# Pairs of scan states added on GpSimd ahead of the summing matmul, and the instance norm moved into the slice before

### Which function is being tuned?

```python
def step(h, abc):                      # the scan, for every channel d and state s
    a_t, b_t, c_t = abc                # exp(delta*A), delta*u*B, C
    h = a_t * h + b_t
    y = jnp.einsum('bds,bs->bd', h, c_t)   # summed over the 16 states
    return (h, y)
...
m = fused.mean(axis=(2, 3), keepdims=True)
v = fused.var(axis=(2, 3), keepdims=True)
normed = (fused - m) * jax.lax.rsqrt(v + EPS)
return x + normed
...
return (x - mu) * jax.lax.rsqrt(var + EPS) * g + b      # layer norm of layers 2 and 3
y = y @ proj_w + proj_b                                 # layer 3
```

### What was edited?

Of the 24 steps of a piece, `n_added` (spread evenly) have their two states added by GpSimd, in place, and summed by one identity matmul in place of two. `n_added` is 7, 24, 0, 24, 24 and 8 in the six slices of an image, and 0 in the opening.

```diff
+    added = [n for n in range(N) if (n + 1) * n_added // N > n * n_added // N]
...
+        def states_added(n):
+            pool.wait_ge(times_c, n + 1)
+            nc.gpsimd.tensor_tensor(k.hw[:, n % 3, 0, :], k.hw[:, n % 3, 0, :], k.hw[:, n % 3, 1, :],
+                                    ALU.add).then_inc(paired, 1)
+
         for n in range(N):
             yield (n + .5) / END
+            if n - 1 in added:
+                states_added(n - 1)
...
             pool.wait_ge(scanned, 2 * n + 2)
             nc.gpsimd.tensor_copy(k.state[:, m * NS + 2 * p:m * NS + 2 * p + 2], k.hw[:, n % 3, :, TT - 1]).then_inc(kept, 1)
+        if N - 1 in added:
+            yield 1
+            states_added(N - 1)
 
     def tensor(pe):
...
-            pe.wait_ge(times_c, n + 1)
-            for sub in range(2):
+            if n in added:
+                pe.wait_ge(paired, added.index(n) + 1)
+            else:
+                pe.wait_ge(times_c, n + 1)
+            for sub in range(1 if n in added else 2):
                 last = nc.tensor.matmul(piece.acc[m][:, 0:TT], k.t["ident"][:], k.hw[:, n % 3, sub, :],
```

```diff
+def instance_norm(k, ended, ready):
...
+        yield INSTANCE[0]
+        sp.wait_ge(ended.stored, 16)
+        after(sp, ready, "channels")
         sp.dma_start(fused, k.d["fused"]).then_inc(loaded, 16)
...
+            yield INSTANCE[1] + (INSTANCE[2] - INSTANCE[1]) * n / 14
+            if n == 0:
+                dve.wait_ge(loaded, 16)
+                after(dve, ready, "normed")
+            c.inc(nc.vector.bn_stats(k.st[:, n * 6:n * 6 + 6], fused[:, mo, q * Q:q * Q + Q]))
...
+        if n == NT - 1 and scanned is not None:
+            pieces.append(instance_norm(k, ps[NT - 1], ready))
```

Two biases are folded into matmuls: that of the first layer norm of layer 2 as a further row under `xn` against a further row of `row_f`, and that of the projection as a row of ones under the projection's input. The VectorE passes that added them go:

```diff
-                dve.wait_ge(scaled, j + 1)
-                nc.vector.tensor_tensor(part, part, row(b, 6), ALU.add).then_inc(shifted, 1)
...
-        norm_3=lambda first, end: layer_norm(k, ready, k.xT, k.xn, windows=k.cw, add_bias=PROJ_B, store=k.d["resid"]),
+        norm_3=lambda first, end: layer_norm(k, ready, k.xT, k.xn, windows=k.cw, store=k.d["resid"]),
...
-                             k.xn[:, 2 * n:2 * n + 2, :].rearrange("p w c -> p (w c)"), start=True, stop=True).then_inc(mm, 1)
+                             k.bias_below_xn[:, 2 * n:2 * n + 2, :].rearrange("p w c -> p (w c)"), start=True, stop=True).then_inc(mm, 1)
```

The order of the merged programs is set anew, and one group of the depthwise convolution goes to TensorE in slice 3 as well as in slice 0:

```diff
-SHARES = ((9.6, 24.8, 6.9, 34.6, 34.8, 0),
-          (0, 100, 0.2),
-          (1.3, 26.6, 20, 18.1, 36.8, 0),
-          (2.8, 48.3, 10.6, 15.4, 41.8, 0.9),
-          (2.1, 149.9, 19, 0),
-          (0, 14, 97.7, 2.8))
-LAG = (0.035, 0.003, 0.026, 0.04, 0.059, 0.006)
-BEND = (0.21, 0, 0.21, -0.32, -0.06, 0.37)
...
+SHARES = ((12, 20.3, 14.5, 30.7, 34.8, 0),
+          (0, 100, 0),
+          (1.3, 26.6, 21.2, 11.4, 36.8, 2.4),
+          (2.4, 48.3, 10.6, 13.5, 41.8, 1.6),
+          (0.1, 122.3, 45.1, 2.8),
+          (0, 14, 129.1, 4.7))
+LAG = (0.039, -0.006, 0.044, 0.043, 0.076, 0.007)
+BEND = (0.29, -0.02, 0.19, -0.32, -0.26, 0.33)
...
+ADDED = (7, 24, 0, 24, 24, 8)
+INSTANCE = (0.605, 0.715, 0.903)
...
-CONV_ON_PE = (0,)
+CONV_ON_PE = (0, 3,)
```

More of the change, by code:

```diff
@@ L255 @@
              m1=[96, 2, FF], m1b=[128, NF], m2=[128, NF, C], rows=[96, 5, C], lnv=[96, 6, 2], f1=[96, 2, FF], f1b=[128, NF],
-             f2=[128, NF, C], proj=[96, 2, C], flip=[96, 1], row_f=[96, 96], row_i=[96, 96], ident=[128, 128])
+             f2=[128, NF, C], proj=[98, 2, C], flip=[96, 1], row_f=[98, 96], row_i=[96, 96], ident=[128, 128])
 CONV_B, D_PAR, LN_G, LN_B, DT_B = range(5)
@@ L389, in setup_sedenion @@
     nc, d = k.nc, k.d
-    loaded, w_ready, b_mm, tmp_s, stored = k.sems(5)
+    loaded, w_ready, b_mm, tmp_s, stored, below = k.sems(6)
     ar = k.arena
@@ L398, in sync @@
         yield 0
+        sp.dma_start(k.arena[97:98, 4608:9216], d["n1_bias"]).then_inc(below, 16)
         sp.dma_start(ws, d["wsed"]).then_inc(loaded, 16)
@@ L408, in sync @@
         sp.wait_ge(stored, 32)
+        sp.wait_ge(below, 17)
     def vector(dve):
@@ L414, in link @@
             dve.wait_ge(tmp_s, own.inc(ins))
+        yield .05
+        nc.vector.memset(k.arena[96:97, 4608:9216], 1.0).then_inc(below, 1)
         for mo in range(2):
@@ L633, with scan @@
 AHEAD = 2
-def scan(k, piece, before=None, following=None, begun=False):
+def scan(k, piece, before=None, following=None, begun=False, n_added=0):
     nc, v = k.nc, k.t["vec384"]
-    bc_even, bc_odd, bc_next, decay, decay_next, inp, scanned, kept, times_c, summed, y_done, reset = k.sems(12)
+    bc_even, bc_odd, bc_next, decay, decay_next, inp, scanned, kept, times_c, summed, y_done, reset, paired = k.sems(13)
     N = NS // 2 * ND
@@ L750, in tensor, with finish @@
             p, m = divmod(n, ND)
-            pe.wait_ge(times_c, n + 1)
-            for sub in range(2):
+            if n in added:
[3 more added lines that the diff above has]
+            for sub in range(1 if n in added else 2):
                 last = nc.tensor.matmul(piece.acc[m][:, 0:TT], k.t["ident"][:], k.hw[:, n % 3, sub, :],
-                                        start=p == 0 and sub == 0, stop=p == NS // 2 - 1 and sub == 1)
+                                        start=p == 0 and sub == 0, stop=p == NS // 2 - 1 and (sub == 1 or n in added))
             last.then_inc(summed, 1)
     return dict(sync=sync, gpsimd=gpsimd, tensor=tensor, scalar=scalar, vector=vector)
-def finish(k, piece, work, fused_read=None):
+def finish(k, piece, work):
     nc, v = k.nc, k.t["vec384"]
     (mean_mm, cent, sq, var_mm, root, rstd, z_mm, z_done, norm, affine, gate, out_mm, out, stored) = k.sems(14)
-    piece.out_mm, piece.out = out_mm, out
+    piece.out_mm, piece.out, piece.stored = out_mm, out, stored
     j, y, sz, fo, rs = piece.j, k.y, k.sz, k.fo, k.y_rstd
@@ L852, in sync @@
         sp.wait_ge(out, 2)
-        if fused_read is not None:
-            sp.wait_ge(fused_read, 32)
         sp.dma_start(k.d["fused"][:, :, TT * j:TT * j + TT], fo).then_inc(stored, 16)
@@ L859, in finish @@
     return dict(sync=sync, tensor=tensor, scalar=scalar, vector=vector)
[L864 to L868, removed]
+def instance_norm(k, ended, ready):
+    nc = k.nc
+    loaded, own, st, root, rstd, normed = k.sems(6)
     fused = k.fin
@@ L872, in sync @@
     def sync(sp):
-        yield 0
+        yield INSTANCE[0]
+        sp.wait_ge(ended.stored, 16)
+        after(sp, ready, "channels")
         sp.dma_start(fused, k.d["fused"]).then_inc(loaded, 16)
-        sp.dma_start(k.w2, k.d["w2"]).then_inc(w2_in, 16)
-        sp.dma_start(k.xres, k.d["x"][b].rearrange("(a p) n -> p a n", p=96)).then_inc(loaded, 16)
     def vector(dve):
@@ L882, in link @@
             dve.wait_ge(own, c.inc(ins))
[L884 to L889, removed]
+        for n in range(12):
+            mo, q = divmod(n, 6)
+            yield INSTANCE[1] + (INSTANCE[2] - INSTANCE[1]) * n / 14
[3 more added lines that the diff above has]
+            c.inc(nc.vector.bn_stats(k.st[:, n * 6:n * 6 + 6], fused[:, mo, q * Q:q * Q + Q]))
         dve.wait_ge(own, c.n)
@@ L894, in vector @@
         nc.vector.tensor_copy(k.rs[:, 0:2], k.mv[:, 0, 1:4:2]).then_inc(st, 1)
-        yield .2
+        yield INSTANCE[2]
         dve.wait_ge(root, 1)
@@ L898, in vector, with scalar, pooled_taps, sync @@
         nc.vector.scalar_tensor_tensor(shift, k.mv[:, 0, 0:4:2], -1.0, k.rs[:, 0:2], ALU.mult, ALU.mult).then_inc(rstd, 1)
+    def scalar(act):
+        yield INSTANCE[2]
+        act.wait_ge(st, 1)
+        nc.scalar.activation(k.rs[:, 0:2], k.rs[:, 0:2], ACT.Sqrt, bias=k.eps[0:96, :]).then_inc(root, 1)
         for mo in range(2):
-            yield .3 + .05 * mo
-            dve.wait_ge(normed, mo + 1)
+            yield INSTANCE[2] + .02
+            act.wait_ge(rstd, 1)
+            nc.scalar.activation(fused[:, mo, :], fused[:, mo, :], ACT.Identity, bias=shift[:, mo:mo + 1],
+                                 scale=k.rs[:, mo:mo + 1]).then_inc(normed, 1)
+    return dict(sync=sync, scalar=scalar, vector=vector)
+def pooled_taps(k, b, ready):
+    nc, t = k.nc, k.t
+    loaded, x1, pooled, t_mm, tvec, w_mm, taps, border, own, w2_in, diagonals = k.sems(11)
+    ready["border"], ready["summed_x"], ready["diagonals"] = (border, 3), (x1, 2), (diagonals, 8)
+    fused = k.fin
+    def sync(sp):
+        yield 0
+        sp.dma_start(k.xres, k.d["x"][b].rearrange("(a p) n -> p a n", p=96)).then_inc(loaded, 16)
+        sp.dma_start(k.w2, k.d["w2"]).then_inc(w2_in, 16)
+    def vector(dve):
+        c = Tally(own)
+        def link(ins):
+            dve.wait_ge(own, c.inc(ins))
+        for mo in range(2):
+            yield .1 * mo
+            if mo == 0:
+                dve.wait_ge(loaded, 16)
             nc.vector.tensor_tensor(k.x1p[:, mo, 1:H + 1, 1:W + 1], fused[:, mo, :].rearrange("p (r c) -> p r c", c=W),
                                     k.xres[:, mo, :].rearrange("p (r c) -> p r c", c=W), ALU.add).then_inc(x1, 1)
-        yield .5
+        yield .6
```

(91 more changed lines are left out.)

### Where does the old version spend its time?

How to read it: one execution, slowest core, us unless ns; L and a number is a source line. 1 busy time by engine, 2 the same in 40 slices (tenths; PEclk the granted TensorE clock), 3 DMA queues, 4 the chain that set the end, 5 groups by cost and what they waited for, 6 DMA issues and landing times. The chain is left out here.

```text
span 9555.7 us, 85286 instructions
## 1 busy us (share of the span) xinstructions
PE 7845.0 (82%) x30314; PEld 4979.6 (52%) x30314; DVE 6736.8 (70%) x9698; ACT 4709.8 (49%) x7615; POOL 1029.4 (11%) x1262
## 2 busy tenths in 40 slices
PE   5666888888879798797987788788887979877979
PEld 3232445654457445563456544565445744565458
DVE  6999668766787757876688766876678775783131
ACT  2444664456544475355753466445654457532421
POOL 1222001110111100110011100101101110010000
PEclk7888998999989899898998899998988989988989
DMA  2222112122121212212112211212112121121010
GB/s 73 72 67 74 49 51 63 50 59 53 50 68 48 71 39 54 65 47 66 51 52 64 61 52 51 64 45 61 53 50 68 49 70 43 49 66 33 21 37 16
DMA packets 195346, 518.87 MB, mean 54 GB/s; under 512 B 16078, under 2 KB 75098, under 8 KB 189114
## 3 DMA queue, kind: packets, MB, share of 16 engines
q1 hardware_dynamic: 194906, 513.20, 19.7%
HBM read 435.28 MB, written 77.86 MB: 54 GB/s over the span
## 5 line engine op out<-in xcount | busy, mean ns | idle before, releaser
L753 PE MATMUL psum<-scan_work,ident 128*128 128x384 f32 x4608 | 1920.7, 544 | 550.1 <-DVE scan_work L705 549.6
L720 DVE TENSOR_TENSOR_SCAN scan_work<-decay,state,scan_work 128x384 f32<-128x384 f32 x2304 | 2208.1, 999 | 2.4
L745 POOL COPY state<-scan_work 128x2 f32<-128x2 f32 x1152 | 1003.7, 871 | 7302.9 <-DVE scan_work L720 7302.9
L700 DVE TENSOR_TENSOR scan_work<-delta_u,b_and_c 128x768 f32<-128x768 f32 x1152 | 1089.5, 946 | 814.4 <-PE psum L753 633.9
L753 PEld LDWEIGHTS psum<-scan_work,ident 128*128 128x128 f32 x4608 | 915.0, 209 | 1273.6 <-DVE scan_work L705 744.0
L661 ACT ACTIVATE decay<-delta,A 128x384 f32<-128x384 f32 x2304 | 1226.8, 603 | 686.5 <-DVE scan_work L720 445.4
L705 DVE TENSOR_TENSOR scan_work<-scan_work,b_and_c 128x768 f32<-128x768 f32 x1152 | 1098.3, 953 | 104.5 <-DMA arena<-in_x 71.1
L1344 PE MATMUL psum<-arena,fc_idft 128*96 128x368 f32 (+1 forms) x2400 | 962.7, 485 | 102.0 <-ACT arena L1361 84.7
L1329 PE MATMUL psum<-arena,dft_fc 96*128 96x368 f32 (+1 forms) x2400 | 979.4, 494 | 69.9 <-PEq L220 61.3
L1361 ACT ACTIVATE arena<-psum,fc1b 128x368 f32<-128x368 f32 (+1 forms) x1200 | 656.8, 567 | 617.7 <-PE psum L1329 602.4
L1598 PEld LDWEIGHTS psum<-arena 96*96 96x96 f32 x6016 | 757.8, 164 | 117.2 <-issue 94.2
(11 more groups left out here) (161 smaller groups left out, 8913.5 us busy)
## 6 DMA issues: line engine op xcount, KB each, us to landing
b_and_c<-bc_scratch SPq DMA_DIRECT2D x384, 768.0 KB, 5.2
arena<-w_hat_scratch SPq DMA_DIRECT2D x8, 2304.0 KB, 13.5
arena<-w_minus_scratch SPq DMA_DIRECT2D x40, 432.0 KB, 4.1
fused_scratch<-gates SPq DMA_DIRECT2D x48, 288.0 KB, 2.9
arena<-fused_scratch SPq DMA_DIRECT2D x8, 1728.0 KB, 15.6
arena<-in_x SPq DMA_DIRECT2D x8, 1728.0 KB, 21.2
spec_in_scratch<-arena SPq DMA_DIRECT2D x48, 288.0 KB, 3.5
arena<-spec_out_scratch SPq DMA_DIRECT2D x16, 864.0 KB, 10.1
```

Of the source, the lines that this page charges most:

```text
L700: nc.vector.tensor_tensor(k.hw[:, n % 3, :, :], piece.du[:, m, :].unsqueeze(1).to_broadcast([128, 2, TT]), k.bc[:, p % 2, 0, :, :], ALU.mu ...
L720: nc.vector.tensor_tensor_scan(k.hw[:, n % 3, sub, :], k.a[:, n % DEEP, sub, :], k.hw[:, n % 3, sub, :], k.state[:, at:at + 1], ALU.mult, ...
L745: nc.gpsimd.tensor_copy(k.state[:, m * NS + 2 * p:m * NS + 2 * p + 2], k.hw[:, n % 3, :, TT - 1]).then_inc(kept, 1)
L753: last = nc.tensor.matmul(piece.acc[m][:, 0:TT], k.t["ident"][:], k.hw[:, n % 3, sub, :], start=p == 0 and sub == 0, stop=p == NS // 2 - 1 ...
```

### How long did it take before?

| | |
|---|---|
| median of 3 runs | 9562.0 us (9558.09 to 9566.23) |
| profiled execution, its own time | 9557.6 us |
| its span | 9555.7 us |
| PE busy | 7845.0 us (82%) |
| DVE busy | 6736.8 us (70%) |
| ACT busy | 4709.8 us (49%) |
| POOL busy | 1029.4 us (11%) |
| granted TensorE clock, mean | 0.900 |

### What was expected?

TensorE and VectorE were taken to bind in turns in the slices of an image. 9562 - 220 (matmuls) - 40 (biases) - 100 (instance norm) + 220 (additions holding VectorE) is about 9420 us, between 9270 and 9640 us.

### What happened to the run time?

Change in run time: -3.3%.

The changed kernel takes 9249.42 us (9236.74 to 9253.24, 3 runs) against 9562.0 us: ratio 0.967, 95% interval [0.9648, 0.9692], 312.6 us less. The profiled execution took 9249.42 us, with a span of 9247.6 us and a mean granted clock of 0.896.

The account below looks back on a forecast made before the run.

Parts of the forecast that it names:

- TensorE loses 601 summing matmuls: Summing of states: 601 matmuls at 544 ns, 327 us of TensorE, counted as 220 us; GpSimd's additions put 220 us back.
- only 27 us of room on VectorE: Fourth slice of an image, which gets 24 additions: VectorE busy 162 of 189 us, so 27 us idle to absorb them.
- An addition that has begun holds VectorE up: GpSimd's additions beside VectorE: each holds VectorE for its 1 us, 601 us in all, of which 220 us on the path.
- The moved instance norm is worth 12 us per image: Start of an image: VectorE's 8.89 us load wait and 4.66 us of statistics go; eight starts at 12 us give 100 us.
- The biases are half on the path: Two folded biases: 64 VectorE passes of 1343 ns go, 86 us, half of it on the path, 40 us.
- The way to the other side: VectorE's chain lengthens 1 us per addition by held port and queued state copies, TensorE gains nothing: 10020 us at worst; slower 0.24.
- The forecast's middle figure, 9670 us: Milder case of the way to the other side: half of the matmul gain kept and a third hidden, 9670 us.

### Why the prediction had the direction and missed the size

The kernel takes 312.6 us less. The largest single part is the moved instance norm: with it put back at the start of slice 0, and the order of the two slices concerned with it, the kernel took 9426.76 us against 9249.42 us, so it is worth 177 us. The additions are worth 134 us (9383.94 us without them), the folded biases 89 us (9338.33 us with them back on VectorE), the new order of slices 1 to 4, with one more convolution group on TensorE, 115 us (9363.94 us with the old one). Each is known to some 20 or 30 us. These are effects of taking away one part from the whole; they add up to 515 us and not to 313, because they need one another: the additions alone, put into the kernel before, made it 62 us slower (9621.39 against 9559.93 us).

The forecast was 9420 us, from 9270 to 9640 us; the measured 9249 us lies below it. Step by step:

- **TensorE loses 601 summing matmuls and gains 220 us by it, and the additions on GpSimd take 220 us back on VectorE, so they come out at nothing.** This is the step that failed most plainly. Both halves were mis-sized. The first took 4608 records for 4608 matmuls and one record's 544 ns for one matmul, 327 us; there are 2304 matmuls of two records and 0.83 us each (1920.7 us over 2304), and 601 of them are 501 us. Against the same kernel without additions, the summing matmuls took 406 us less (1901.6 to 1495.9 us) and all of TensorE's work 337 us less, the rest of it having grown by 69 us. That the 337 us come close to the forecast's 327 is chance. In the second half an addition was taken to hold VectorE for its full 1 us, 601 us in all. VectorE's busy time rose by 321.8 us (6608.3 us without additions, 6930.1 us with them), 0.54 us for each. The net was 134 us in place of nothing: TensorE had 337 us less work and idled 200 us more. The part of an image where the forecast saw only 27 us of room on VectorE (162 of 189 us busy) was not cut at the slices; in the slice itself it is 26 us (174.9 of 200.7 us), so that reading holds.
- **An addition that has begun holds VectorE up: this mechanism of that term was right.** GpSimd and VectorE do hold each other up. In this stretch of the kernel after, two scans, which take 1.92 us together undisturbed, take 2.61 us:

```profile
3356.63 0.95 DVE L710 TENSOR_TENSOR scan_work<-scan_work,b_and_c 128x768 f32<-128x768 f32 x1
3357.50 2.61 DVE L725 TENSOR_TENSOR_SCAN scan_work<-decay,state,scan_work 128x384 f32<-128x384 f32 x2
3357.66 1.63 POOL L746 TENSOR_TENSOR scan_work<-scan_work 128x384 f32<-128x384 f32 x1 [2.71 <-DVE scan_work L710]
3360.17 0.19 POOL L757 COPY state<-scan_work 128x2 f32<-128x2 f32 x1 [0.88 <-DVE scan_work L725]
```

  The addition starts at 3357.66 us, just after the first scan began, and ends at 3359.29 us, 1.63 us later, though the shortest addition of the run takes 0.99 us. The times fit an addition that first waits for the scan, and a second scan that then waits for it: 0.69 us lost. The Trainium skill (SBUF — State Buffer, "Who interferes with whom") has VectorE instructions with two SBUF inputs contend with a GpSimd instruction that reads SBUF, whoever starts first going ahead; this stretch agrees. By the Trainium skill's GPSIMD Engine Reference, "Elementwise — side-by-side cycle accounting", 2.6 cycles per element would make 384 elements 0.83 us (estimate); the shortest here is 0.99 us.
- **The moved instance norm is worth 12 us per image and 100 us in all.** With the order of the first and the last slice it was worth 177 us. The forecast took the wait for the load (8.9 us) and ten of the twelve statistics (4.7 us), rounded their sum down to 12 us, and gave the scaling behind them no price. The masked convolution of TensorE waits until x is added and pooled, and x was added 31.8 us after the start of the image before and 13.4 us after it now: 18.4 us earlier. With the norm put back, the first slice of an image alone was 19.8 us longer, of the 26 us by which the change shortened it; the folded biases account for the other 6 us. This term and that of the additions put the time below the range.
- **The biases are half on the path, 40 us.** They were on it in full, as far as the runs can tell: 64 passes of 1.34 us, 86 us, and 89 us measured. The first stands between a layer norm and the matmuls that wait for it. In the kernel before, TensorE's first transform waited for the pass that adds it, 70.8 us in 17 waits:

```profile
PE psum L1274 <- DVE arena L1072: 70.8, 17, 9.3
```

  No matmul waits for the second directly. It is added to the residual, whose store waits for it, and one later weight load waits for the store. But it stands in VectorE's list between the pieces of a norm that TensorE does wait for. With it back, the slice was 3.9 us longer and TensorE waited 11.5 us in it for VectorE's norm in place of 9.5 us.
- **The new order was given no term.** By what the runs show, it goes with whether the additions pay. In the kernel before they took 238 us of work from TensorE and gave it 308 us of idle time; in the new one 337 and 200 us. TensorE takes its list in order, and a pair that comes late from GpSimd stops all that stands behind it: 101 waits of 375 us in all in the kernel before with additions, 77 waits of 263 us in the new. That the order (with the convolution group) is a cause, and not only the moved norm and the biases, shows in the four middle slices of an image, where no norm moved. Without additions they took 727.6 us in the kernel before and 727.7 us in the new one. With additions, and norm and biases as in the new kernel, they took 724.7 us in the old order and 709.7 us in the new. Order and convolution group were only put back together, so their shares stay open. About a quarter of the difference between costing 62 us and giving 134 us lies in the last slice of an image: 8 additions lengthened it by 8.7 us in the kernel before, with the granted clock falling from 0.95 to 0.89, and by 0.4 us in the new one. In the new kernel that slice has both another order and the moved norm, and no run tells the two apart.
- **The way to the other side** was that the held port, and state copies queued behind additions, lengthen VectorE's chain by 1 us for each addition. Nothing like 601 us came: VectorE had 322 us more to do, and waited 23.8 us for state copies in place of 2.0 us without additions. In the kernel before, the additions alone did end on that side, but by 62 us: VectorE had 335 us more to do there and TensorE 308 us more idle time. The forecast's middle figure, 9670 us, does not follow exactly from its terms: with 163 us of TensorE's 327 kept and two thirds of 601 us on the path it is 9660 us.

That GpSimd makes the additions and not VectorE brought nothing that can be measured. With the same additions made by VectorE the kernel took 9234.02 us, [0.9644, 0.9676] of before, against [0.9648, 0.9692], and VectorE's busy time was 6932.2 against 6930.1 us.

### What carries over to other kernels?

Work that waits at the head of a stage for a transfer and a short serial chain is worth more to move than its busy time says: read from the timeline how long after the stage's start the next engine gets its input. Elementwise work with two inputs, given to GpSimd beside a VectorE that runs two-input operations most of the time, did not free VectorE here; count for VectorE what it would have taken itself. And where engines follow fixed lists, a saving on one engine that lengthens a hand-over must be tried together with the order of the list: the same 601 additions cost 62 us in the kernel before and gave 134 us in the one with the new order.

### What did the runs show of the hardware that was not expected?

The cost of the additions to VectorE was the same on either engine to within 3 us in 320: 0.54 us each with GpSimd making them and 0.56 us each as its own instructions. Of the 322 us that GpSimd's additions cost it, 261 us are in the scans (1001 to 1114 ns on average, the longest 1761 ns) and 27 us in the depthwise convolution (607 to 633 ns on average). GpSimd's own figure, 1.8 us on average for an addition whose shortest is 0.99 us, says little of what it costs.

The mean granted TensorE clock followed its idle time: 0.904 in the changed kernel without its additions (TensorE 84% busy), 0.896 in the changed kernel (82%), 0.879 with the additions in the kernel before (79%). With the additions put into the kernel before, the summing matmuls took 393 us less (1920.7 to 1527.5 us) but the whole of TensorE's work only 238 us, so that its other work grew by 155 us; in the changed kernel it grew by 69 us. That the lower clock is the cause is not shown; as an estimate, it would make most of it: 5924 us of other work at 0.900 become 142 us longer at 0.879, and 5994 us at 0.904 become 54 us longer at 0.896.

Here an f32 matmul of 128x384 leaves two records of 486 ns (median) each (4608 records for 2304 matmuls, 1202 fewer with 601 fewer); a count of records is not a count of matmuls.
